# Converting expert slots into row numbers one sequence at a time, between pairs of gathers

**Trace summary.** How to read it: one execution, slowest core, us unless ns; L and a number is a source line. 1 busy time by engine, 2 the same in 40 slices (tenths; PEclk the granted TensorE clock), 3 DMA queues, 4 the chain that set the end, 5 groups by cost and what they waited for, 6 DMA issues and landing times. The chain is left out here.

```text
span 578.5 us, 21742 instructions
## 1 busy us (share of the span) xinstructions
PE 504.1 (87%) x6636; PEld 434.5 (75%) x6636; DVE 451.6 (78%) x1764; ACT 373.5 (65%) x1173; POOL 344.4 (60%) x532
## 2 busy tenths in 40 slices
PE   2898988999899899899987699898999999999950
PEld 1476776766687677767765598897999999999940
DVE  5789999999989999999989654854666666667652
ACT  4466767666676666676644678575677777777720
POOL 3323225678656866686772756645566665667755
PEclk9999999999999999999989679899999999999985
DMA  7323333333322322122231324244565556555642
GB/s 221 75 61 77 82 71 79 74 98 89 77 63 59 74 51 46 48 61 52 51 71 44 101 77 122 79 115 125 147 166 161 161 157 166 151 164 149 172 113 69
DMA packets 126703, 58.10 MB, mean 100 GB/s; under 512 B 54144, under 2 KB 122112, under 8 KB 126592
## 3 DMA queue, kind: packets, MB, share of 16 engines
q1 hardware_dynamic: 117824, 39.04, 27.0%
q0 software_dynamic: 8192, 16.79, 10.2%
q10 hardware_dynamic: 576, 0.88, 0.5%
HBM read 28.10 MB, written 24.64 MB: 91 GB/s over the span
## 5 line engine op out<-in xcount | busy, mean ns | idle before, releaser
L1283 POOL DMA_INDIRECT expert_in<-xn,slot_r x128 | 126.4, 988 | 89.0 <-DVE slot_r L906 64.0
L1354 POOL DMA_INDIRECT ga<-expert_out,row_all x128 | 121.7, 951 | 76.0 <-DVE yb L1246 32.3
L715 PE MATMUL chb<-xbT,wcur 128*128 128x128 f32 x1152 | 156.8, 280 | 0.0
L715 PEld LDWEIGHTS chb<-xbT,wcur 128*128 128x128 f32 x1152 | 144.5, 197 | 0.0
L415 ACT ACTIVATE pT<-chb 128x512 f32<-128x512 f32 x128 | 76.5, 598 | 88.9 <-DVE mx L923 46.3
L1239 DVE TENSOR_TENSOR hT<-sil,chb 128x256 f32<-128x256 f32 x144 | 60.5, 420 | 81.5 <-ACT sil L505 80.1
L522 ACT COPY wcur<-wgu 128x512 f32 x144 | 90.5, 629 | 6.7 <-issue 6.4
L505 ACT ACTIVATE sil<-chb 128x256 f32<-128x256 f32 x144 | 55.3, 384 | 56.7 <-PE chb L715 51.3
L923 DVE TENSOR_REDUCE mx<-chb 128x8 f32<-128x512 f32 x128 | 85.5, 677 | 4.8 <-PE chb L626 4.4
L1309 POOL TENSOR_TENSOR tq<-t,rr 128x128 f32<-128x128 f32 x64 | 26.9, 420 | 47.4 <-issue 43.0
L740 PE MATMUL pp<-wdn,hT 128*128 x288 | 46.1, 283 | 2.5 <-DVE yb L1246 1.9
(11 more groups left out here) (142 smaller groups left out, 1107.4 us busy)
## 6 DMA issues: line engine op xcount, KB each, us to landing
xb<-expert_in SPq DMA_DIRECT2D x144, 64.0 KB
expert_out<-yb SPq DMA_DIRECT2D x72, 128.0 KB
xa<-x SPq DMA_DIRECT2D x16, 256.0 KB, 3.3
out<-oo SPq DMA_DIRECT2D x32, 128.0 KB
qk<-qk SPq DMA_DIRECT2D x64, 48.0 KB
wgu<-w_gu SPq DMA_DIRECT2D x16, 128.0 KB, 2.7
expert_in<-xn,slot_r POOLq DMA_INDIRECT x128
ga<-expert_out,row_all POOLq DMA_INDIRECT x128, 3.0
```

The lines of the kernel that those rows point to most:

```text
L715: last = nc.tensor.matmul(chb[:, b % 4, n * P:(n + 1) * P], wcur[:, b % 3, n * P:(n + 1) * P], xbT[:, b % 4, :], start=True, stop=True)
L1283: nc.gpsimd.indirect_dma_start(xs_dram, bass.IndirectOffsetOnAxis(ap=slot_r[:, q % 4, 2 * v + k:2 * v + k + 1], axis=0), xn2[:, t % 16, :] ...
L1354: nc.gpsimd.indirect_dma_start(ga[:, q % 2 * TPS + v, j, :], None, ys_dram[0:blocks * P, :], bass.IndirectOffsetOnAxis(ap=row_all[:, q * T ...
```

**Starting point.**

- time, median of 3 runs: 575.84 us (574.34 to 576.15)
- profiled execution, its own time: 580.28 us
- its span: 578.5 us
- busy, PE / DVE / ACT / POOL: 504.1 / 451.6 / 373.5 / 344.4 us
- gathers (L1354): 128, 951 ns each; 76.0 us idle before them
- chain that ended last, PE: 36% of the span
- from one block's first matmul to the next's, undisturbed: 1.45 us (363.85 to 365.30 us)
- last TensorE work on the chain: 556.92 us, 0.72 us long
- last gather issued: 572.94 us

**Computes.**

```python
x = x + attn(_layernorm(x))                       # 16 heads of 8, window 32
h = _layernorm(x).reshape(-1, 128)                # T = 16 * 512 tokens
routing_weights, selected = sparsemixer_eval(h @ router_w.T, 0.01)    # top 2 of 8
dense_w = zeros((T, 8))
dense_w[tok, selected[:, k]] += routing_weights[:, k]                 # k = 0, 1
for e in range(8):
    g = silu(h @ w_gate[e].T) * (h @ w_up[e].T)   # 256 wide
    out = out + dense_w[:, e:e + 1] * (g @ w_down[e].T)
return x + out
```

**Patch.** The conversion is done for one sequence at a time, as a generator of seven operations. Sequence 0 (and 12) is converted before its gathers; the next sequence's seven operations are issued two by two behind each of the four pairs of gathers. Each still waits for the one before. A wait for the second part's limits stays ahead of sequence 12.

```diff
-            def rows(part):
-
-                q0, q1 = PARTS[part]
-                pool.wait_ge(limits_ok, part + 1)
-                part_past, part_slots = past[:, q0:q1, :, :], slot_all[:, q0:q1, :]
-                link(nc.gpsimd.tensor_tensor(part_past, part_past, jumps[:, q0:q1, :].unsqueeze(2)
-                                             .to_broadcast([P, q1 - q0, 2 * TPS, 2 * EXP]), ALU.mult))
+            def rows(q):
+
+                q_past, slots = past[:, q, :, :], slot_all[:, q, :]
+                link(nc.gpsimd.tensor_tensor(q_past, q_past, jumps[:, q, :].unsqueeze(1)
+                                             .to_broadcast([P, 2 * TPS, 2 * EXP]), ALU.mult))
+                yield
                 half = EXP
                 while half:
-                    link(nc.gpsimd.tensor_tensor(part_past[:, :, :, 0:half], part_past[:, :, :, 0:half],
-                                                 part_past[:, :, :, half:2 * half], ALU.add))
+                    link(nc.gpsimd.tensor_tensor(q_past[:, :, 0:half], q_past[:, :, 0:half],
+                                                 q_past[:, :, half:2 * half], ALU.add))
                     half //= 2
-                link(nc.gpsimd.tensor_tensor(part_slots, part_slots, part_past[:, :, :, 0], ALU.subtract))
-                link(nc.gpsimd.tensor_copy(row_all[:, q0 * TPS:q1 * TPS, :].rearrange("p (q v) k -> p q (v k)", q=q1 - q0),
-                                           part_slots))
+                    yield
+                link(nc.gpsimd.tensor_tensor(slots, slots, q_past[:, :, 0], ALU.subtract))
+                yield
+                link(nc.gpsimd.tensor_copy(row_all[:, q * TPS:(q + 1) * TPS, :].rearrange("p v k -> p (v k)"), slots))
+
+            def some(work, count):
+
+                for _ in range(count):
+                    next(work, None)
 
             for part, (q0, q1) in enumerate(PARTS):
-                rows(part)
+                pool.wait_ge(limits_ok, part + 1)
+                some(rows(q0), 2 * EXP)
                 for q in range(q0, q1):
+                    work = rows(q + 1) if q + 1 < q1 else iter(())
                     blocks = 2 * TPS * (q + 1) + (part + 1) * (SLACK + 1)
...
                               .then_inc(gath[q % 2 * TPS + v], 16)
+                        some(work, 2)
```

**Outcome.** Slower: a run takes 1.5% more time than it did.

The changed kernel takes 584.79 us (median of 9 runs, 583.32 to 588.98) against 576.31 us before (median of 10). The ratio is 1.0148, with a 95% interval of 1.0121 to 1.0175: it is 8.5 us slower.

What follows compares the result with a forecast made beforehand. TensorE was taken to bound the expert phase, and GpSimd's gathers the end after its last block. The terms -3.9 + 5.7 - 2.6 - 0.6, about -1.4 us, gave 574.3 us, range 571.0 to 578.8.

Steps and rivals of the forecast that it cites:

- The lag that follows from it: Twelve-sequence part: eight sequences lag 0.3 us each, the last recovers 1.6 us, so the lag is nearly absorbed.
- strongest rival: Conversion at 2.4 us net a sequence: lag up to 4.3 us, end near 579 us; chance of slower 0.25.
- Long GpSimd operations stall TensorE through VectorE: Before the first gather: one sequence at a time gives back nearly all of 3.9 us, every later block earlier.
- The price of a sequence's conversion: Seven small operations added a sequence: about 2.2 us with gaps, some 0.3 us hidden in idle before gathers, so 1.9.
- The last sequence of the first part would win back 1.6 us: End of the twelve-sequence part: the last sequence, without conversions behind it, recovers 1.6 us of lag.
- The conversion ahead of the thirteenth sequence: Its 3.8 us for the last four sequences shrinks, but a store gates the gathers 0.6 us after, so no gain.
- The last part has no slack: Last four sequences: three conversions cost 5.7 us, against 2.6 us of idle and about 0.6 us of a stall.
- The bounding engine: TensorE bounds the expert phase at 1.45 us a block; after its last, near 558 us, GpSimd's gathers set the end.

**Why the prediction was wrong.**

The prediction was 574.3 us, in a range of 571.0 to 578.8, with 0.45 for faster; the change made the kernel 8.5 us slower. The step that failed is the price of converting one sequence between its gathers: it was put at 1.9 us and measured 2.6 us, against 1.6 us of idle that could take it up. The lag that follows from it had been called nearly absorbed and stands at nothing in the sum; it measured 9.5 us.

**The main cause.** GpSimd's own queue became the limit. Converting one sequence between its gathers costs GpSimd 2.6 us (12.63 us from one sequence's first gather to the next's, against 10.05 us for eight gathers alone), while the blocks of one sequence take TensorE about 11.65 us and leave GpSimd only 1.6 us idle. Over nine sequences of the first part, GpSimd took 12.74 us each instead of 11.69 us, a lag of 9.5 us. With the conversion interleaved in the last part alone the kernel ran 3.3 us slower than before; interleaved in the first part alone it took 577.5 us (576.2 before), with a lag of 9.1 us in its trace and 4.0 us of waits filled by it at the end. With two sequences converted together, one operation behind each pair of gathers, so half the operations over as many gathers, the kernel took 571.9 us, 4.3 us faster than before: the lag went away. The prediction had named this course as its strongest rival, at 2.4 us a sequence, and saw the kernel end near 579 us by it. (Its 4.3 us of lag do not follow from its own numbers: eight times 2.4 - 1.61 us, less 1.6 us, is 4.7 us.)

**Long GpSimd operations stall TensorE through VectorE: right, with a size that is less sure than it looks.** In the kernel before, a 128x32 VectorE operation took 4.09 us while GpSimd's 3.45 us multiply ran, and ended with it (367.37 and 367.31 us); TensorE stood idle for 1.87 us until VectorE had copied a block:

```profile
367.81 1.42 DVE L1112 TENSOR_SCALAR cnt_i<-cnt_i 128x32 int32<-128x32 int32 x1
...
368.33 0.71 PE L740 MATMUL pp<-wdn,hT 128*128 x4 [1.87 <-DVE yb L1246]
```

After the change the first of these VectorE operations took 0.58 us. The kernel before with only that multiply cut into twelve, and the first addition into six, took 572.2 us, ratio 0.9933 (0.9904 to 0.9962): 3.9 us were forecast and 3.9 us measured, with 2.2 to 5.5 us as the interval. The Trainium skill, in "SBUF — State Buffer", section "Who interferes with whom", says that GpSimd and some VectorE operations exclude one another for a whole instruction; by that rule it is the length of a single operation that counts. The trace agrees where the two overlap: the 128x32 shift shown above took 1.42 us and ended with GpSimd's first addition, which lasted 1.80 us; it took 0.47 us beside the twelve multiplies of 0.47 us, and 0.17 us after the change.

The exact match of the two 3.9 us may be in part luck. In the trace of before, three blocks took 8.24 us instead of 4.35 us. Where only the last part was interleaved, the conversion of the first part is the same, the VectorE operation took 4.02 us, TensorE stood idle for 1.84 us, and three blocks took 7.08 us (361.89 to 368.97 us), 2.7 us too many. The block interval with the idle time in it is the same in both (3.57 and 3.55 us); the two behind it are not (2.55 and 2.12 us before, 2.04 and 1.49 us there). These other 1.2 us of before go with a lower granted clock behind the idle time: 0.57 from 369 to 373 us, with two of the four microseconds at 0.50, the lower of TensorE's two levels (1.2 GHz), and eight matmuls that took 1.43 us there instead of 1.06 us. In the other trace the granted clock stayed at 1.00.

```profile
369.00:373.00 4.00, 4.00 (x23) 3.71 (x22) 3.63 (x14) 1.06 (x4) 2.82 (x6) 0.57 0.18 55
```

(The sixth value behind the length is the granted clock.)

**The price of a sequence's conversion: the term that was mis-sized.** It was put at 1.9 us and measured 2.6 us. The operations were nearly right (0.47, 0.32, 0.55 for two, 0.21, 0.20 and 0.20 us, 1.95 us together). The gaps were not: the forecast counted about 0.25 us of them and took 0.3 us off as hidden in the idle ahead of the gathers; they came to 0.65 us. Each pair of operations, one waiting for the other, is followed by 0.37 to 0.47 us of idle before the next gather, which is no saving on the 0.30 us that stand between two gathers anyhow. Behind a single operation it is 0.27 us. So the run with one operation behind each pair of gathers paid little more than the operations themselves: its one conversion of the last part, for two sequences, cost 2.6 us (22.69 us for sixteen gathers, against 20.10 us for sixteen alone), which is 1.3 us a sequence and inside the slack. How much of this came from the smaller number and how much from the place of the operations was not tested apart. With 1.61 us of slack, 1.9 us would have meant 0.3 us of lag a sequence and 2.6 us means 1.0 us, three times as much: near a threshold the error in the excess is what counts, not the error in the cost. The Trainium skill, in "GPSIMD Engine Reference", section 3.1, says that each GpSimd instruction passes two dispatch hops in software; the trace agrees in kind, as a 128x8 operation still takes 0.20 us where the 128x128 multiply, with sixteen times the elements, takes 0.47 us.

**The last sequence of the first part would win back 1.6 us: wrong in the reckoning.** It has no conversion behind its gathers, but it had none before either. Its eight gathers take 10 us from the first one in both kernels, so a lag that stands at their start still stands at their end. And the lag began with the third sequence, so nine sequences built it up, not eight. By its own terms the prediction had 8 x 0.3 - 1.6 = 0.8 us of lag left, and its sum left that out.

**The conversion ahead of the thirteenth sequence: wrong, in the change's favour.** I read the 0.60 us of idle behind it as a wait for a store, so that a shorter conversion would buy nothing. Rows of before (first) and after:

```profile
530.11 1.00 POOL L1354 DMA_INDIRECT ga<-expert_out,row_all  x1 [0.60 <-DMA expert_out<-yb]
```

```profile
528.79 1.00 POOL L1361 DMA_INDIRECT ga<-expert_out,row_all  x1 [0.67 <-POOL row_all L1341]
```

Nearly the same idle time follows the shorter conversion, with GpSimd's own last operation named as releaser, and this stretch shrank by 1.65 us, the whole difference in length (4.01 us against 2.34 us). So the idle time was no wait for the store.

**The last part has no slack: right in kind.** From the thirteenth sequence's first gather to the last gather it took 47.18 us instead of 42.83 us, 4.35 us more (three conversions of 2.6, 2.6 and 3.0 us, less 4.0 us of waits that they filled); less the 1.65 us above, 2.7 us, where the forecast had 2.5 us net for the whole of it. That is close partly by luck, as a price that was too low and a gain of 1.65 us that was left out cancelled.

**The bounding engine.** The forecast let TensorE set the pace until its last block. After the change it did so only up to the third sequence. From there GpSimd did, and VectorE, which combines gathered rows in the same order as it copies blocks, was at last held up too. VectorE's timeline after:

```profile
543.97 0.35 DVE L1252 SCALAR_TENSOR_TENSOR acc<-ga,w,xa 128x128 f32<-128x128 f32 x1 [2.44 <-DMA ga<-expert_out,row_all]
544.35 0.35 DVE L1256 SCALAR_TENSOR_TENSOR oo<-ga,w,acc 128x128 f32<-128x128 f32 x1
544.62 0.41 DVE L1239 TENSOR_TENSOR hT<-sil,chb 128x256 f32<-128x256 f32 x1
```

It waited 2.44 us for a gather, with the product of the next block (hT) standing behind it, and TensorE's next block came 2.48 us after the last instead of 1.45 us; the same happened once near 519 us (2.75 us). That cost the end nothing, since TensorE began its last block at 547.56 us and GpSimd had gathers to issue until 575.97 us.

**What to carry to other kernels.**

Before work is moved into an engine's idle time, take the slack per period from the rows, and price the move with the gaps between dependent operations included; if cost and slack are close, count how many periods the excess adds up over, as 0.7 us mis-sized on one sequence became over 6 us on nine. To end a stall that a long GpSimd operation causes on VectorE, shorter operations are enough, without interleaving: cut in place, ahead of 8.9 us of idle, it gave 3.9 us, and where interleaving is wanted, fewer and wider operations, one behind each pair of gathers instead of two in a chain, kept it inside the slack.

**What the runs showed of the hardware.**

- GpSimd operations chained by a semaphore: 128x8 0.20 us, 128x64 0.32 us, 128x128 multiply 0.47 us; a gather behind them starts 0.27 to 0.47 us later, and behind a conversion done in one go 0.60 to 0.68 us later. In the run with two sequences converted together, 0.27 us stood behind an operation that was alone between two gathers.
- A stall of 1.95 us between the first two gathers of the fifteenth sequence, with no releaser, stands in the kernel before and in the one with the split multiply (1.95 us too), and one of 1.86 us in the one with two sequences converted together, where the gather ahead of it had waited only 0.30 us. In the changed kernel it is gone (0.48 us there), and so it is in the two with one part interleaved (0.30 and 0.48 us). About 1.6 us were thus hidden in the comparison of the last parts. What it is stays open.
- After 1.87 us without a matmul TensorE's granted clock fell to 0.50 in one trace, and after 1.84 us it did not in another, with the same code around it.
- The same instructions ahead of the changed code ended 4.7 us apart in two profiled executions; a stretch taken from a local start, and the medians of the timed runs, were needed to see 8.5 us where the two spans differ by 3.1 us.
